# Mixer: the weights of the first two slots loaded, and the first split, one stage earlier

## The edit

Five buffers of the mixer's weights are allocated ahead of `mixer_steps`, on the side where the experts' tensors were. The queue of `mixer_steps` loads slot 0, waits for its split, and loads slot 1; GpSimd splits slot 0 there. `mixer_groups` takes the same buffers and semaphores (counts go on) and drops these two loads and this split.

```diff
--- before.py
+++ after.py
@@ -164,8 +164,11 @@
                     experts_and_norm(nc, sem, clear_stages, spare, sb, banks, I, xT, x, o, ex_w, st_w, cst, eps,
                                      x_dram)
                     c_x.close()
-                    mixer_steps(nc, sem, sb, banks, I, xT, cst, eps, acs_dram, tab_dram, st_w)
-                mixer_groups(nc, sem, sb, banks, I, xT, o, cst, eps, acs_dram, tab_dram, yb, wogh, wogl, ymul)
+                    mg_w = (sb(c_xt, "mg_ws", [P, KD, 2 * P], side="right"),
+                            [sb(c_xt, f"mg_wh{i}", [P, KD, 2 * P], F32R, side="right") for i in range(2)],
+                            [sb(c_xt, f"mg_wl{i}", [P, KD, 2 * P], F32R, side="right") for i in range(2)])
+                    mixer_steps(nc, sem, sb, banks, I, xT, cst, eps, acs_dram, tab_dram, st_w, mg_w)
+                mixer_groups(nc, sem, sb, banks, I, xT, o, cst, eps, acs_dram, tab_dram, yb, wogh, wogl, ymul, mg_w)
             mixer_out_and_ffn(nc, sem, sb, banks, I, o, cst, eps, yb, wogh, wogl, ymul, x_dram, out_tok)
 
 
@@ -1267,11 +1270,13 @@
     return [(0, n, first)] + ([(n, PAIRS, 0)] if n < PAIRS else [])
 
 
-def mixer_steps(nc, sem, sb, banks, I, xT, cst, eps, acs_dram, tab_dram, weights):
+def mixer_steps(nc, sem, sb, banks, I, xT, cst, eps, acs_dram, tab_dram, weights, mg_w):
 
     ident = cst[:, C_ID:C_ID + P]
     with ExitStack() as c:
         _, wh, wl = weights
+        mws, mwh, mwl = mg_w
+        s_mw, s_mhi, s_mlo = sem("mg_w"), sem("mg_hi"), sem("mg_lo")
         db = sb(c, "st_db", [P, 1])
         al = sb(c, "st_al", [P, 1])
         na = sb(c, "st_na", [P, 1])
@@ -1293,6 +1298,9 @@
             def _(sp):
                 sp.dma_start(db[:], I["dt_bias1"]).then_inc(s_in, 16)
                 sp.dma_start(al[:], I["a_log1"]).then_inc(s_in, 16)
+                sp.dma_start(mws[:], I["w_in1"][0]).then_inc(s_mw, 16)
+                sp.wait_ge(s_mlo, 1)
+                sp.dma_start(mws[:], I["w_in1"][1]).then_inc(s_mw, 16)
                 sp.wait_ge(s_acs, 1)
                 sp.dma_start(acs_dram, acs[:]).then_inc(s_out, 16)
                 sp.wait_ge(s_acs, 7)
@@ -1305,6 +1313,11 @@
                 pool.memset(go[:], 1.0).then_inc(s_go, 1)
                 pool.wait_ge(s_go, 1)
                 pool.memset(go[:].rearrange("p (b t) -> p b t", t=SEQ)[:, :, 0:1], 0.0).then_inc(s_go, 1)
+                pool.wait_ge(s_mw, 16)
+                pool.tensor_scalar(mwh[0][:], mws[:], 1.0, 0.0, ALU.mult, ALU.add).then_inc(s_mhi, 1)
+                pool.wait_ge(s_mhi, 1)
+                pool.tensor_tensor(mwl[0][:], mws[:], mwh[0][:].bitcast(F32), ALU.subtract).then_inc(s_mlo, 1)
+                pool.wait_ge(s_mlo, 1)
 
             @block.tensor
             def _(pe):
@@ -1358,7 +1371,7 @@
                         dve.tensor_scalar(to, src, sign, None, ALU.mult).then_inc(s_acs, 1)
 
 
-def mixer_groups(nc, sem, sb, banks, I, xT, acc, cst, eps, acs_dram, tab_dram, yb, wogh, wogl, rs):
+def mixer_groups(nc, sem, sb, banks, I, xT, acc, cst, eps, acs_dram, tab_dram, yb, wogh, wogl, rs, mg_w):
 
 
     ident = cst[:, C_ID:C_ID + P]
@@ -1408,9 +1421,7 @@
             count[who] += 2
 
     with ExitStack() as c:
-        ws = sb(c, "mg_ws", [P, KD, 2 * P])
-        wh = [sb(c, f"mg_wh{i}", [P, KD, 2 * P], F32R) for i in range(2)]
-        wl = [sb(c, f"mg_wl{i}", [P, KD, 2 * P], F32R) for i in range(2)]
+        ws, wh, wl = mg_w
         wos = [sb(c, f"mg_wos{i}", [P, DM]) for i in range(2)]
         yh = sb(c, "mg_yh", [P, PAIRS, P], F32R)
         yl = sb(c, "mg_yl", [P, PAIRS, P], F32R)
@@ -1491,8 +1502,6 @@
                         sp.wait_ge(s_hc, (g - 1) * PAIRS * 2)
                     sp.dma_start(tabs[g % 2][:].rearrange("p a m c -> p (a m c)"), tab_dram[g]).then_inc(s_step, 16)
 
-                load_w(0)
-                load_w(1)
                 load_tables(0)
                 for n in range(3):
                     load_rows(n)
@@ -1551,7 +1560,6 @@
                     pool.wait_ge(s_sqt, n + 1)
                     pool.tensor_tensor(ssq[:, t], ssq[:, t], sq[:], ALU.add).then_inc(s_sq, 1)
 
-                split(0)
                 for s in range(NSTEP + 2):
                     last = turned_pair(s - 1) if s else None
                     if last is not None and (s % PS == 1 or s > NSTEP):
```

## The program it belongs to

```python
h = x * jax.lax.rsqrt(jnp.mean(x * x, axis=-1, keepdims=True) + EPS) * norm_w
proj = jnp.einsum('bsd,od->bso', h, in_proj_w)
gate = proj[..., :D_INNER]
hBC = proj[..., D_INNER:D_INNER + CONV_DIM]
dt = proj[..., D_INNER + CONV_DIM:]
hBC = jax.nn.silu(causal_conv(hBC, conv_w, conv_b))
...
dt = jax.nn.softplus(dt + dt_bias)
A = -jnp.exp(A_log)
...
A_cs = jnp.cumsum(Ac, axis=-1)
L = jnp.exp(segsum(Ac))
M = jnp.einsum('bcihn,bcjhn->bcijh', Ch, Bh) * jnp.transpose(L, (0, 2, 3, 4, 1))
Y_diag = jnp.einsum('bcijh,bcjhp->bcihp', M, hc)
```

## Where the time went without the edit

| what | us |
|---|---|
| median of three runs | 2571.89 (2567.72 to 2571.96) |
| the profiled execution | 2572.07 |
| its span | 2570.3 |
| TensorE busy in it | 2378.4 (93%) |
| VectorE busy | 1840.6 (72%) |
| ScalarE busy | 1504.5 (59%) |
| GpSimd busy | 1213.2 (47%) |

### Profiler output for the unedited kernel

One profiled execution on the slowest core, in us unless ns is written; L12 is line 12 of the kernel. 1 busy time (PEld: TensorE's weight loads), 2 busy tenths in 40 slices (PEclk: granted clock), 3 DMA queues, 4 the chain that ended last, 5 costly groups with the idle time before them and its releaser, 6 DMA issues. The chain is left out here.

```text
span 2570.3 us, 38269 instructions
## 1 busy us (share of the span) xinstructions
PE 2378.4 (93%) x13836; PEld 1923.2 (75%) x13836; DVE 1840.6 (72%) x3052; ACT 1504.5 (59%) x3201; POOL 1213.2 (47%) x782
## 2 busy tenths in 40 slices
PE   5979999977659999999999999999999999779997
PEld 4559999976446777777777777777777777569996
DVE  4558888874537866866866966857857857597777
ACT  2355584553327966956956857867857768632221
POOL 1228888864224643633634625724625535432212
PEclk9989999988869999999999999999999999889999
DMA  2010020021022412322312312313312213201100
GB/s 83 26 61 7 1 66 2 1 70 34 30 86 88 124 58 79 110 65 77 119 50 80 113 54 92 97 58 99 94 60 96 87 62 99 92 25 50 41 35 34
DMA packets 108541, 167.42 MB, mean 65 GB/s; under 512 B 9489, under 2 KB 77457, under 8 KB 107329
## 3 DMA queue, kind: packets, MB, share of 16 engines
q1 hardware_dynamic: 108352, 164.97, 20.2%
HBM read 158.58 MB, written 6.36 MB: 64 GB/s over the span
## 5 line engine op out<-in xcount | busy, mean ns | idle before, releaser
L78 PE MATMUL mg_pb<-xTh,mg_wh 128*128 128x512 f32 x1152 | 479.5, 416 | 16.7 <-POOL mg_wl L1525 16.7
L1535 POOL TENSOR_TENSOR mg_y<-mg_hT,mg_sg 128x512 f32<-128x512 f32 x128 | 187.8, 1467 | 598.2 <-DVE mg_hT L1771 598.2
L79 PE MATMUL mg_pb<-xTl,mg_wh 128*128 128x512 f32 x1152 | 453.7, 394 | 0.0
L80 PE MATMUL mg_pb<-xTh,mg_wl 128*128 128x512 f32 x1152 | 452.3, 393 | 0.0
L1719 DVE SCALAR_TENSOR_TENSOR mg_hT<-mg_pb,mg_cw,mg_hT 128x510 f32<-128x510 f32 (+2 forms) x432 | 318.8, 742 | 31.4 <-ACT mg_hT L1891 22.7
L605 DVE TENSOR_TENSOR_SCAN o<-ss_da,ss_dbx 128x1024 f32<-128x1024 f32 x128 | 291.5, 2283 | 53.6 <-PE ss_dbx L686 48.9
L1746 DVE TENSOR_TENSOR mg_m<-mg_gb,mg_cb 128x384 f32<-128x384 f32 x512 | 265.7, 550 | 71.6 <-ACT mg_gb L1941 68.2
L78 PEld LDWEIGHTS mg_pb<-xTh,mg_wh 128*128 128x128 f32 x1152 | 217.3, 189 | 75.9 <-issue 19.2
L686 PE MATMUL ss_dbx<-ss_diag,ss_uT 128*128 128x128 f32 x2048 | 253.7, 278 | 8.6 <-DVE o L605 7.6
L548 ACT ACTIVATE ss_da<-dt,ss_na 128x510 f32<-128x510 f32 x256 | 170.3, 714 | 146.3 <-DVE o L605 146.1
L80 PEld LDWEIGHTS mg_pb<-xTh,mg_wl 128*128 128x128 f32 x1152 | 217.2, 189 | 51.3
(11 more groups left out here) (321 smaller groups left out, 5387.3 us busy)
## 6 DMA issues: line engine op xcount, KB each, us to landing
mg_abc<-acs_rows SPq DMA_DIRECT2D x256, 256.0 KB, 3.4
mg_ws<-in_w_in SPq DMA_DIRECT2D x72, 512.0 KB, 3.6
mg_wos<-in_w_out SPq DMA_DIRECT2D x64, 256.0 KB, 3.7
ss_c<-c_rows SPq DMA_DIRECT2D x8, 1024.0 KB, 5.7
ff_ws<-in_w SPq DMA_DIRECT2D x7, 1024.0 KB, 4.8
x<-in_x SPq DMA_DIRECT2D x16, 256.0 KB, 4.2
ip_ws<-in_w_in SPq DMA_DIRECT2D x8, 512.0 KB, 3.5
ff_w2s<-in_w SPq DMA_DIRECT2D x7, 512.0 KB, 5.8
```

The lines of the kernel that those rows point to most:

```text
L78: pe.matmul(out, lhs[0], rhs[0], start=start, stop=False)
L79: pe.matmul(out, lhs[0], rhs[1], start=False, stop=False)
L80: return pe.matmul(out, lhs[1], rhs[0], start=False, stop=stop)
L1535: pool.tensor_tensor(yb[:, p % RING, t], hT[s % 2][:, t], sg[s % 2][:, t], ALU.mult).then_inc(s_y2, 1)
```

## Measured

The edit hardly moved the run time (-0.45%).

| | before, us | changed, us |
|---|---|---|
| median of six executions each | 2569.22 (2566.66 to 2571.96) | 2556.90 (2554.48 to 2561.50) |
| ratio | | 0.9955, 95% interval 0.9944 to 0.9967 |
| profiled execution, span | 2570.3 | 2552.7 |
| mixer's block opens | 742.97 | 735.12 |
| TensorE's first projection after it | 8.72 | 0.04 |

The change makes the kernel 12.3 us faster by the medians. The three executions of before that were known ahead of it had a median of 2571.89; with three more it is 2569.22.

The account below looks back on a forecast made before the run. The prediction took TensorE's wait for slot 0's load and split at the mixer's opening as the limit. Its sum was 2571.9 - 8.7 = 2563.2 us; it forecast 2563.4 us, range 2560 to 2568.

Parts of the forecast that it names:

- slot 0's load and split set the start of the mixer: At the mixer's opening, TensorE's first projection waits for slot 0, landed at 748.17, and its split, 1.04 and 2.34 us.
- The 8.7 us for the hand-over: Between the steps' stage and the mixer's groups, TensorE begins when the block opens: 751.69 - 742.97 = 8.7 us less.
- the steps' stage stays as long: In the steps' stage, slot 1 lands near 725.3, before the store due at 732.98, so the stage's end stays.
- the next limits: After the mixer's opening, ScalarE's first tap comes 5.42 us after the first matmul; its small tables land by 746.8.
- The half-speed start there: At the mixer's opening, TensorE's slow start, a matmul each 0.43 us, was to stay.
- The rival: Mixer's stage, over 1400 us: new buffer places and row-load times cost 1%, 14 us, giving about 2577; chance of slower 0.04.
- So the rest moves up as a whole: After 760 us TensorE is busy 12.00 of 12 us, so everything later shifts by the full 8.7 us.
- The time from which the sum started, 2571.9 us: Whole kernel before the change: 2571.9 us, from which the 8.7 us were subtracted.
- the margin that the forecast had added: Whole kernel: the sum gave 2563.2 us, the forecast was set at 2563.4 us.

## Review

### Why the prediction missed, point by point

The prediction was 2563.4 us, with a range of 2560 to 2568; the median came at 2556.9 us, below the range. Faster was right, with a forecast gain of 8.5 us against a measured 12.3 us by the medians (8.5 to 14.4 by the ratio's interval, worked out on 2569.22).

- **That slot 0's load and split set the start of the mixer: right.** The main cause of the gain is that TensorE no longer waits there for slot 0's load and its split into a high and a low part. Its first projection came 8.72 us after the mixer's block opened, and comes 0.04 us after it now. With that time put back by memsets alone and all else of the change kept, the kernel took 2569.21 us against 2570.91 before (ratio 0.9998, 0.9988 to 1.0007): without the earlier start no gain clear of the noise is left.
- **The 8.7 us for the hand-over, small issues and load and split in series: right.** With only slot 0's load moved, the first projection came 3.56 us after the opening, where 8.72 - 3.56 = 5.2 us is the part of the load with the issues ahead of it, and the kernel was 5.4 us faster by the medians (3.1 to 7.5). The load took 3.4 us from its issue to its use before (744.78 to 748.17), and 3.5 us in the steps' stage. The Trainium skill (page "SBUF — State Buffer", section "The DMA setup-cost knee (why "@ 1 MiB" ≠ asymptote)") gives about 2 us plus the bytes at 436 GB/s; that makes an estimated 3.2 us for 512 KB, with which the trace agrees to within 0.3 us.
- **That the steps' stage stays as long, and the next limits don't take the gain back: right.** From the store of the tables to the opening it is 6.08 us (6.04 before), and ScalarE's first step on the projections follows the first matmul by 5.56 and 4.61 us in two executions (5.42 before). The half-speed start there stayed, as forecast, though not in its length: 5.2 us before, 6.1 and 3.4 us in the two. Of 8.7 us, 8.4 arrive at the start of the last stage. Loading slot 1 in the mixer's stage again leaves opening to end at 1817.3 us.
- **The rival, that the buffers' new places or the row loads at other times might slow the mixer: not seen.** The places alone gave a ratio of 0.9995 (0.9987 to 1.0004), and with all of the change at most 0.3 us of the 8.7 is lost on the way to the last stage.
- **"So the rest moves up as a whole": this step failed by a small term.** The last stage, the gated feed-forward with the mixer's output, took 341.7 us from its first matmul to the end before, and 340.1 us in the changed kernel, so that the traces are 10.0 us shorter from the mixer's opening to the end, not 8.7. Of the 1.6 us, 1.4 are there once one VectorE operation on 128x1 has passed: before, it started 0.07 us after GpSimd had begun a second subtraction and took 1.23 us, to the end of it; with the time put back it started 0.05 us ahead of that and took 0.16 us, and the last stage was 1.3 us shorter (340.4 us) there too, although the mixer's projections started 8.07 us after its opening. The changed kernel has the operation ahead of the second subtraction as well. So this term isn't shown to belong to the change; it may be how two engines happened to meet.
- **The time from which the sum started, 2571.9 us: this step failed most.** Executions of the unchanged kernel lie between 2563.05 and 2572.67 us, and gather about 2567 and about 2571.5 us; two of the three known ahead were of the upper group. With six the median is 2569.22, 2.7 us lower. A range that reached 3.4 us below the forecast left little room for that.
- **What is left, 12.3 - 10.0 = 2.3 us, isn't tied to any part of the change.** Ahead of the mixer two executions of the changed kernel differ by 7.3 us (opening at 735.12 and 742.42), and the kernel that keeps the early load and split, with only the time put back, is at most 3.1 us faster than before, of which its trace shows 1.9 us behind the opening. By means in place of medians, the changed kernel is 11.8 us faster in the first timing and 11.4 in the second, which is nearer to 10.0; that the rest is chance is argued from the scatter, not shown.

The account of the miss: 2563.4 - 2556.9 = 6.5 us, of which 2.7 are the starting time, 2.3 the scatter of the executions as argued above, 1.3 the last stage less what the mixer kept back (1.6 - 0.3), and 0.2 the margin that the forecast had added.

### What to carry to other kernels

Where a stage begins with load, conversion and matmul in series, and the stage before it has its queue and its converting engine free, the first tile's load and conversion can run there; the gain is read as the time from the block's opening to the first matmul, and 8.4 of the 8.7 us reached the last stage here. The following tile's load need not move if the first tile's matmuls cover it: with it left in the mixer's stage, opening to end was the same 1817.3 us. For a change worth a few tenths of a per cent, take the starting time from more than three executions, and compare the traces from the stage that the change touches to the end, so that the clock of the stages ahead drops out. What is left can still hold chance: 1.4 us of the 10.0 here hang on whether one small operation starts just before or just after another engine's.

### What the runs showed of the hardware

- The granted clock falls differently in executions of one program: between 105 and 128 us, with TensorE busy 21.55 to 21.57 of 23 us, it was 0.85 in one execution of the changed kernel and 1.00 in another. By 133 us the second had gained 3.2 us on the first. In all, the mixer opened anywhere from 735.1 to 743.2 us in seven profiled executions of six programs.
- The half-speed start of a burst isn't of one length: from the first matmul to the first at full speed it was 5.2 us at the mixer's opening before (after 16.7 us of idling), and 6.1 and 3.4 us in two executions of the changed kernel (after 8.1 us); at the last stage's start 6.1 us before, and 3.2 and 4.3 us in these two. Two executions of one program, with the same work of TensorE ahead, differ in both places. In all of them matmuls of 512 columns started 0.43 us apart and then 0.23 us apart, the clock's levels of 1.2 and 2.4 GHz. The Trainium skill (page "TensorE: Matmul & The Clock Gate", section "Wait — 56ns, not 53.3ns?") gives 426.7 and 215.7 ns for 512 columns back to back; the trace agrees at half speed and shows 0.23 us at full, and it is the 0.23 us that counts here.
- GpSimd's split of a slot, 128x1024 float32, took 1.05 and 2.38 us beside the steps' matmuls, against 1.04 and 2.34 us at the hand-over before, where no other engine computed.
- A VectorE operation of 0.16 us (scalar_tensor_tensor on 128x1, float32) took up to 1.28 us where it started inside a GpSimd tensor_tensor on 128x512 of 1.29 us. At one place of the last stage it took 0.65 to 1.28 us in six of seven executions and ended within 0.02 us of the GpSimd instruction that was running; in the seventh it started 0.10 us before that one's end and took 0.16 us.
